# Factorization machine over 391 vocabulary tiles: x in chunks of sixteen tiles with two buffers, in place of twelve tiles with four

### What is the reference?

```python
# x: (1024, 50000) int32, zeros and ones; V: (50000, 64) f32; bias: (50000, 1) f32
xf = x.astype(V.dtype)
sum_sq = jnp.sum((xf @ V) ** 2, axis=-1)
sq_sum = xf @ jnp.sum(V * V, axis=-1)
y = g_bias + xf @ bias + 0.5 * (sum_sq - sq_sum)[:, None]
```

### Which lines change?

The chunk grows from twelve to sixteen tiles (24 chunks, 64 KB read per partition), the buffers of x and of V's parts go from four to two, and V is split one chunk ahead in place of two. The last chunk comes as two DMAs of ten and six tiles. TensorE's wait in the middle of a chunk is on a semaphore that ScalarE raises by 23 at its start and by one more once the last DMA of the last chunk has landed; it no longer waits for VectorE there. ScalarE squares only half of the second piece (512 columns of each of two tiles stay with it), and VectorE takes the other half in two operations beside the third piece. The comparison of the sums of squares moves from GpSimd to VectorE, ahead of the last part of y.

```diff
-GROUP = 12
+GROUP = 16
 CHUNK = 2
 SUBS = GROUP // CHUNK
-SLOTS = 4
-W_SLOTS = 4
-AHEAD = 2
+SLOTS = 2
+W_SLOTS = 2
+AHEAD = 1
...
-PART_SUBS = SUBS // 2
-PART_WORDS = X_WORDS // 2
+PART_SUBS = 5
+PART_WORDS = PART_SUBS * CHUNK * BATCH
...
-SQUARED = [0, 1, 3, 4, 5]
-CHECKED = 2
+SQUARED = [(0, 0, LEAD * BATCH), (1, MID * BANK // 2, MID * BANK // 2), (3, 0, MID // 2 * BANK),
+           (4, 0, MID // 2 * BANK), (5, 0, BANK)]
+CHECKED = [(1, 0, MID * BANK // 2), (2, 0, BANK)]
...
-            pool.wait_ge(piece_squared, len(SQUARED))
-            nc.gpsimd.tensor_scalar(row_wide[:, 1:], square_sums[:, :], SQUARE_256, None, ALU.is_ge).then_inc(sums_flagged, 1)
...
-            nc.scalar.activation(act_warm[:, :], ones[:, :], ACT.Square)
-            for i, of in enumerate(SQUARED):
-                sum_squares(i, of)
+            nc.scalar.activation(act_warm[:, :], ones[:, :], ACT.Square).then_inc(second_part_in, CHUNKS - 1)
+            act.wait_ge(last_part_landed, 16)
+            act.wait_ge(second_part_in, CHUNKS - 1)
+            nc.scalar.activation(act_warm[:, :], ones[:, :], ACT.Square).then_inc(second_part_in, 1)
+            for i, (of, first, n) in enumerate(SQUARED):
+                sum_squares(i, of, first, n)
...
-            dve.wait_ge(piece_landed[CHECKED], 16)
-            narrow(piece_bf(CHECKED), LAST_ROWS).then_inc(top_step, 1)
-            dve.wait_ge(top_step, 3)
+            steps = 2
+            for of, first, n in CHECKED:
+                dve.wait_ge(piece_landed[of], 16)
+                for at in range(first, first + n, BANK):
+                    narrow(piece_bf(of)[:, at:at + BANK], PIECES[of][2]).then_inc(top_step, 1)
+                    steps += 1
+                    dve.wait_ge(top_step, steps)
...
             sum_parts(2)
             sum_parts(3)
+            dve.wait_ge(piece_squared, len(SQUARED))
+            nc.vector.tensor_scalar(row_wide[:, 1:], square_sums[:, :], SQUARE_256, None, ALU.is_ge).then_inc(sums_flagged, 1)
             finish_y(1)
...
                         if k == PART_SUBS:
-
-                            pe.wait_ge(x_checked, (body * SLOTS + s) * SUBS + k + 2)
+                            pe.wait_ge(second_part_in, body * SLOTS + s + 1)
```

More of the change, by code:

```diff
@@ L133, in fm_kernel @@
         last_part_landed = sem("last_part_landed")
+        second_part_in = sem("second_part_in")
         v_landed = [sem(f"v_landed{s}") for s in range(V_SLOTS)]
@@ L254, in _, with sum_squares @@
                 pool.dma_start(piece_bf(i), src).then_inc(piece_landed[i], 16)
-            pool.wait_ge(piece_squared, len(SQUARED))
-            nc.gpsimd.tensor_scalar(row_wide[:, 1:], square_sums[:, :], SQUARE_256, None, ALU.is_ge).then_inc(sums_flagged, 1)
         @block.scalar
         def _(act):
-            def sum_squares(i, of):
-                rows, n = PIECES[of][2], PIECES[of][1] * PIECES[of][4]
+            def sum_squares(i, of, first, n):
+                rows = PIECES[of][2]
                 act.wait_ge(piece_landed[of], 16)
@@ L265, in sum_squares @@
                     act.wait_ge(piece_squared, i)
-                nc.scalar.activation(squares_off[0:rows, 0:n], piece_bf(of), ACT.Square,
+                nc.scalar.activation(squares_off[0:rows, 0:n], piece_bf(of)[:, first:first + n], ACT.Square,
                                      accum_out=square_sums[0:rows, i:i + 1]).then_inc(piece_squared, 1)
             act.wait_ge(constants_set, CONSTANTS)
-            nc.scalar.activation(act_warm[:, :], ones[:, :], ACT.Square)
-            for i, of in enumerate(SQUARED):
-                sum_squares(i, of)
+            nc.scalar.activation(act_warm[:, :], ones[:, :], ACT.Square).then_inc(second_part_in, CHUNKS - 1)
[4 more added lines that the diff above has]
+                sum_squares(i, of, first, n)
             act.wait_ge(flag_ready, 1)
@@ L392, in _ @@
             sum_parts(1)
-            dve.wait_ge(top_step, 4)
+            dve.wait_ge(top_step, steps + 1)
             nc.vector.tensor_scalar(row_wide[:, 0:1], top_of_row[:, :], float(BF16_256), None,
```

### Where does the old version spend its time?

The page is one execution under the profiler, slowest core; times in us unless marked ns, Lnnn a source line. Parts: engine busy times, 40 slices in busy tenths (PEclk is TensorE's granted clock), DMA queues, the critical chain, the costliest instruction groups (busy, mean ns, idle before and its releaser), DMA issues.

```text
span 514.2 us, 7577 instructions
## 1 busy us (share of the span) xinstructions
PE 334.1 (65%) x3133; PEld 314.6 (61%) x3133; DVE 419.8 (82%) x584; ACT 8.5 (2%) x12; POOL 23.0 (4%) x44
## 2 busy tenths in 40 slices
PE   1268757577665668756577664677656578665687
PEld 0258746467664657746467664677655567565686
DVE  8989878789787888878799787888878798788876
ACT  1000000000000000000000000000000000000005
POOL 1000000000000000000000000000000000030000
PEclk9997878888787887878888787888787887797899
DMA  9999999999999999999999999999999999999994
GB/s 242 231 252 214 220 239 227 234 216 243 219 231 233 217 252 224 220 240 224 238 214 228 232 234 228 218 235 225 238 228 217 256 218 226 236 213 214 209 211 90
DMA packets 7974, 115.49 MB, mean 225 GB/s; under 512 B 1024, under 2 KB 1184, under 8 KB 3744
## 3 DMA queue, kind: packets, MB, share of 16 engines
q0 software_dynamic: 5520, 102.40, 92.9%
q1 hardware_dynamic: 2448, 13.02, 6.5%
HBM read 217.81 MB, written 0.00 MB: 424 GB/s over the span
## 4 chain that ended last, share of the span: by engine, by line
PE 56%; another core or an unknown queue 26%; DMA 16%; DVE 1%; issue 1%; POOL 0%; POOLq 0%
PE acc L439 56%; DMA x_all<-x_main 16%; DVE xv L374 0%; DVE top_bits L321 0%; DVE y_sb L382 0%; DVE xv L380 0%; POOL x_all L242 0%; POOL x_all L244 0%; DVE row_wide L394 0%; DVE wide_count L401 0%; POOLq L545 0%
## 5 line engine op out<-in xcount | busy, mean ns | idle before, releaser
L439 PE MATMUL acc<-w_bf,x_all 128*128 128x198 bf16 x3072 | 327.3, 278 | 166.4 <-DMA x_all<-x_main 163.5
L439 PEld LDWEIGHTS acc<-w_bf,x_all 128*128 128x128 bf16 x3072 | 309.3, 110 | 185.1 <-issue 128.6
L321 DVE TENSOR_TENSOR top_bits<-top_bits,x_all 128x2048 uint16<-128x2048 uint16 x192 | 235.2, 1225 | 84.2 <-DMA x_all<-x_main 78.5
L242 POOL DMA_DIRECT2D x_all<-x_main x31 | 18.3, 594 | 418.5 <-PE acc L439 417.7
L297 DVE TENSOR_REDUCE v_sum<-v_sq 128x12 f32<-128x768 f32 (+1 forms) x33 | 30.9, 935 | 0.0
L304 DVE TENSOR_TENSOR w_bf<-v_rest,w_bf 128x768 bf16<-128x768 f32 x32 | 30.7, 959 | 0.0
L295 DVE TENSOR_TENSOR v_rest<-v_in,w_bf 128x768 f32<-128x768 f32 x30 | 28.5, 951 | 0.0
L293 DVE TENSOR_TENSOR v_sq<-v_in 128x768 f32<-128x768 f32 x30 | 28.5, 950 | 0.0
L299 DVE CAST w_bf<-v_rest 128x768 bf16<-128x768 f32 x32 | 17.8, 555 | 0.0
L292 DVE CAST w_bf<-v_in 128x768 bf16<-128x768 f32 x30 | 16.6, 553 | 0.0
L266 ACT ACTIVATE squares_off<-x_tail 128x2048 bf16<-128x2048 bf16 (+2 forms) x5 | 6.6, 1313 | 493.0 <-DMA x_tail<-x_lead 492.3
(11 more groups left out here) (43 smaller groups left out, 24.5 us busy)
## 6 DMA issues: line engine op xcount, KB each, us to landing
x_all<-x_main POOLq DMA_DIRECT2D x31, 3072.0 KB, 51.2
v_in<-v_groups SPq DMA_DIRECT2D x15, 780.0 KB, 20.1
x_all<-x_main POOLq DMA_DIRECT2D x2, 1536.0 KB, 42.6
v_first<-v_start SPq DMA_DIRECT2D x1, 1007.5 KB, 4.9
x_tail<-x_lead POOLq DMA_DIRECT2D x1, 512.0 KB, 47.8
x_tail<-x_mid POOLq DMA_DIRECT2D x1, 512.0 KB, 49.7
x_tail<-x_mid POOLq DMA_DIRECT2D x2, 256.0 KB, 50.7
x_tail<-x_end POOLq DMA_DIRECT2D x2, 80.0 KB, 50.3
```

The costliest lines, as they stand in the source:

```text
L242: pool.dma_start(x_bf[s][:, :], x_main[c, :, :]).then_inc(x_landed[s], 16)
L321: nc.vector.tensor_tensor(top_bits[:, :], top_bits[:, :], x_sub(s % SLOTS, k).bitcast(U16), ALU.max).then_inc(x_checked, 1)
L439: mm = nc.tensor.matmul(block_of(q), x[:, n * P:(n + 1) * P], w, start=False, stop=False, skip_group_check=True)
```

### How fast was the old version?

| | |
|---|---|
| device time, median of three | 515.88 us (515.83 to 515.92) |
| the profiled execution: its own time, and the span in its trace | 516.04 us, 514.2 us |
| busy: TensorE matmul, VectorE, ScalarE, GpSimd | 334.1, 419.8, 8.5, 23.0 us |
| DMA queue of x: packets, MB written, share of 16 engines | 5520, 102.40 MB, 92.9% |
| DMA queue of V: packets, MB, share | 2448, 13.02 MB, 6.5% |
| mean granted TensorE clock | 0.849 |
| first x DMA issued | 1.24 us |
| from issue to landing of a whole chunk, median | 51.2 us |

### What did the forecast say?

The prediction took the DMA engines, mostly loading x, to bound the kernel. It summed 515.88 - 0.2 (larger DMAs) - 0.7 (end) = 515.0 us, range 513.8 to 518.5.

### Did it help?

Slower: a run takes 0.77% more time than it did.

| | before | changed |
|---|---|---|
| device time, median | 515.9 us (6 runs, 515.77 to 517.38) | 520.27 us (6 runs, 520.01 to 520.75) |
| ratio | | 1.0077, 95% interval 1.0064 to 1.0091 |
| span of the profiled execution | 514.2 us | 518.4 us |
| mean granted TensorE clock | 0.849 | 0.842 |

The changed kernel is 4.4 us slower, where 0.9 us less was forecast.

What follows compares the result with a forecast made beforehand.

Steps and rivals of the forecast that it cites:

- this wait: TensorE's wait for V's parts: VectorE's check and split take 17.1 us, ready 2.3 us before the next chunk; not expected to show.
- the price of one more DMA: Last chunk's x as two DMAs: takes about as long as a whole one, 14.55 us; one DMA more costs hardly anything.
- the refill: Reloading x with two buffers: 17.0 us needed against 19.4 us for a chunk to land, 2.4 us left; not expected to show.
- this rival: Refill starts later than reckoned: 3 us more overruns by 0.6 us, times 22 refills 13 us, about 528 us; slower overall 0.23.
- Larger DMAs: x loads over the whole kernel: eight fewer chunks, with the same bytes, save 0.2 us in all.
- The end of the change: After the last x part lands: TensorE starts earlier, the chain behind it gains a comparison; gain 0.7 us in all.
- ScalarE's pass: At the last landing: ScalarE's small operation passes it to TensorE in 0.4 us, not 1.28 us behind a check; 0.9 us earlier.
- one comparison: In the chain behind TensorE at the end: one small comparison more on VectorE, costing 0.2 us.
- VectorE's two further maxima: VectorE's added work at the end: fits before TensorE's first bank is ready, so no time was counted for it.

### Why the kernel became slower, and which steps of the prediction held

**The main cause.** The changed kernel takes 520.27 us against 515.9 us because V's parts for the last chunk come too late. V is split one chunk ahead, and VectorE does it behind its eight maxima over the chunk before: that chunk landed at 480.27 us, the maxima took 10.0 us and the split 6.8 us, and TensorE could start on the parts at 497.07 us. The last chunk doesn't take a whole chunk's time to arrive, since it comes as ten tiles and six: its first ten had landed at 492.3 us. V's parts came 4.8 us behind x. TensorE was busy with the chunk before until 493.09 us and then stood idle for 3.98 us. It still had all sixteen tiles and the seven of the pieces to do, 12.73 and 4.95 us in one stretch, and nothing behind it that could hide the delay. The last sum of y began at 516.14 us against 511.94 us before, 4.2 us later; that is the difference of the spans, 518.4 against 514.2 us. With the split for that one chunk put ahead of the maxima, and nothing else changed, the kernel took 515.01 us: the whole loss and 0.9 us more came back. In its trace the last seven tiles start 5.18 us earlier, 504.46 against 509.64 us. 3.98 us of that is the idle time, and 1.08 us is TensorE's pace: it took 24.44 us for the last two chunks and not 12.79 + 12.73 = 25.52 us. The granted clock was 0.58 from 497.07 to 500.00 us, right behind the idle time, and stayed at 1.00 from 486.00 us to the end of the two chunks where the idle time was gone. The kernel before with only the lead cut from two chunks to one took 517.97 us against 515.88 us, and three buffers with the short lead gave nothing back (520.6 us): the short lead with the split behind the maxima costs, not the number of x buffers. A lead of two chunks with sixteen tiles wasn't tried.

**The step that failed.** The prediction reckoned that VectorE's maxima and split would have V's parts ready 2.3 us before the next chunk, and put this wait at nothing. The duration was right (17.1 us forecast, 16.8 us measured); what it was compared with was wrong for one chunk. By its sum the next whole chunk lands 19.4 us later, as the one before it did (480.27 - 460.91 us); the first part of the last chunk landed 492.3 - 480.27 = 12.0 us later. 16.8 us against 12.0 us is the 4.8 us. The prediction had looked at the last chunk of the kernel before, which comes in two DMAs that took 14.55 us together: it took from that the price of one more DMA, and not that TensorE can start when the first of the two has landed. Its range, up to 518.5 us, had no place for such a loss; the one way to end slower that it priced was the refill.

**Two buffers feed the DMA engines.** The prediction gave the refill 2.4 us of room, and named an overrun as the strongest way to end slower, at 528 us. It held that the refill wouldn't show, and it didn't. The share of the DMA engines is 1.01 and the rate 228 GB/s written in both kernels over nearly the whole span. TensorE's 128 matmuls took 12.3 to 13.9 us in every chunk, less than the 14.9 us reckoned, and GpSimd issued each refill 5.0 to 9.3 us before the landing of the chunk that was still queued. With the 1.8 us that the prediction allowed for a DMA to get going, the room was 3.2 us at the least. With three buffers the changed kernel took 520.6 us, within the interval of the two-buffer kernel. The result has the sign of this rival, but not its cause.

**Larger DMAs save little, and nothing of it shows.** Forecast was 0.2 us. The last x of the last chunk landed at 499.61 us against 500.06 us, 0.45 us earlier, with 1,152 packets of x fewer. In three other traces it was 499.48 and 499.64 us with sixteen tiles and 499.94 us with twelve, so 0.3 to 0.6 us earlier. That it comes from the larger x DMAs isn't shown: V's loads had become fewer and larger too, 2,016 packets in place of 2,448. None of it reached the time: the changed kernel with the split ahead took 515.01 us, and the end of the change alone, with twelve tiles and four buffers, 514.96 us. In the first, the last part of x landed at 499.48 us, but TensorE was still on the ten tiles of the first part and started the last seven tiles at 504.46 us; in the second, the part landed at 499.94 us, TensorE was waiting, and started them at 504.30 us. As the two traces read, the ten tiles of the first part give back what the data had gained; another cut of the last chunk wasn't tried. VectorE would have held it up as well: with the split put first it had no idle time from 460.8 us to the first sum of y at 507.59 us. With the split put first, sixteen-tile chunks with two buffers make no difference in time that these runs can tell. That this kernel took the 515.0 us of the forecast is luck: the saving of the DMAs that the forecast counted isn't in it.

The Trainium skill, "DMA: Bandwidth & Descriptors", section "Anatomy of one DMA — SWDGE (gpsimd) path", fits a DMA issued by GpSimd as about 2.0 us fixed plus its bytes at 436 GB/s, most of the fixed part being completion. The trace agrees on the rate: two chunks of the changed kernel landed 69.39 - 50.06 = 19.33 us apart, for 8.39 MB read, 434 GB/s. With another DMA queued, the fixed part didn't add here: before the change the last two halves of six tiles landed 500.06 - 485.51 = 14.55 us behind the chunk ahead of them, and a whole chunk 485.51 - 471.00 = 14.51 us. The two landings of the changed kernel:

```profile
50.06 10.04 DVE L324 TENSOR_TENSOR top_bits<-top_bits,x_all 128x2048 uint16<-128x2048 uint16 x8 [5.09 <-DMA x_all<-x_main]
...
69.39 10.04 DVE L324 TENSOR_TENSOR top_bits<-top_bits,x_all 128x2048 uint16<-128x2048 uint16 x8 [2.59 <-DMA x_all<-x_main]
```

**The end of the change.** Forecast was a gain of 0.7 us, 0.9 us from ScalarE's pass less 0.2 us for one comparison on VectorE. With the end alone, the kernel took 514.96 us against 515.88 us: 0.9 us. TensorE started 0.26 us behind the landing of the last part and not 1.28 us, a gain of 1.02 us. The comparison cost nothing that shows, where 0.2 us was forecast: from the start of the last sum of VectorE over TensorE's banks to its next step it was 510.33 - 509.28 = 1.05 us, against 511.48 - 510.42 = 1.06 us before. VectorE's two further maxima ended at 506.27 us, before the first bank's sum at 507.41 us, as forecast. In the changed kernel this gain isn't to be seen, since TensorE was at the last chunk from 497.07 to 509.80 us and didn't wait for the last part.

So the end was forecast about right (0.7 us, 0.9 us measured) and the refill rightly put at nothing, the saving of the larger DMAs didn't reach the time, and a wait that the prediction had dismissed made the result.

### What carries over to other kernels?

Work that is prepared ahead must be timed against the earliest moment at which its partner can arrive, for the last, smaller pieces above all: a lead that suffices between whole chunks can fail once, at the end, where no later work hides it. With a short lead, put the preparation ahead of the work that nobody waits for, at least in the last pass. Here that was the maxima over the chunk before the last: no refill waited for them any more, as one does in the passes before. Steady share and rate of the DMA engines beside an earlier last landing tell that a slower kernel lost its time behind the data and not in it.

### What did the runs show of the hardware that was not expected?

With refills issued 5.0 to 9.3 us before the queued chunk landed (27.8 us from issue to landing, against 51.2 us), the DMA engines kept the same share and rate, 1.01 and 228 GB/s written. TensorE's pace on the late last chunk followed the granted clock and differed between kernels: in the kernel before with a lead of one chunk it took 11.11 us for 96 matmuls (116 ns each) at a granted clock of 0.74, in the changed kernel 12.73 us for 128 (99 ns each) at 0.87. TensorE had stood idle for about 4 us before both. The windows below are means over both levels: with a lead of one the clock was 0.50 (1.2 GHz) from 498.19 to 501.00 us, 0.51 to 504.00 us and 1.00 (2.4 GHz) behind that, and in the changed kernel 0.58 to 500.00 us, 0.85 to 503.00 us and 1.00 behind that. The two windows, the first of the kernel before with a lead of one, the second of the changed kernel:

```profile
498.19:509.30 11.11, 11.11 (x98) 10.61 (x99) 9.40 (x10) 6.31 (x8) 0.00 (x0) 0.74 0.82 158
```

```profile
497.07:509.80 12.73, 12.73 (x130) 12.44 (x131) 12.21 (x14) 6.39 (x11) 0.00 (x0) 0.87 0.77 149
```

Why it stayed low longer in the one than in the other wasn't tried. Where the split was put first, TensorE wasn't idle at this point, and the clock was 1.00 from 492.40 to 504.60 us.
